# State-space layer: decay matrices of all tiles made in the preparation stage

**Profiler page.** The page is one execution under the profiler, slowest core; times in us unless marked ns, Lnnn a source line. Parts: engine busy times, 40 slices in busy tenths (PEclk is TensorE's granted clock), DMA queues, the critical chain, the costliest instruction groups (busy, mean ns, idle before and its releaser), DMA issues. The chain is left out here.

```text
span 1116.3 us, 12225 instructions
## 1 busy us (share of the span) xinstructions
PE 626.8 (56%) x3375; PEld 510.3 (46%) x3383; DVE 619.6 (56%) x1878; ACT 378.3 (34%) x1017; POOL 415.7 (37%) x448
## 2 busy tenths in 40 slices
PE   1941442888863226545621720494997334499975
PEld 1410432677762215444520300353875333399965
DVE  2587536888865303222237698523699735444433
ACT  3656342333425012222226210544111422155532
POOL 1015331555533233222225110314997220477731
PEclk9975655999986555566555765596999655599996
DMA  5600000000000035545520000000000010499944
GB/s 191 165 1 0 1 1 0 1 1 1 1 1 1 15 102 163 151 136 158 154 72 0 0 0 0 1 1 0 1 1 1 1 38 1 177 329 315 330 144 114
DMA packets 48291, 77.25 MB, mean 69 GB/s; under 512 B 5416, under 2 KB 29488, under 8 KB 48096
## 3 DMA queue, kind: packets, MB, share of 16 engines
q1 hardware_dynamic: 43088, 61.44, 18.1%
q0 software_dynamic: 4848, 10.75, 2.9%
q10 hardware_dynamic: 288, 4.28, 1.0%
HBM read 61.58 MB, written 14.87 MB: 68 GB/s over the span
## 5 line engine op out<-in xcount | busy, mean ns | idle before, releaser
L219 POOL TENSOR_TENSOR RSTD<-VPE,MHALF 128x4 f32<-128x4 f32 x72 | 82.0, 1139 | 293.0 <-DVE VPE L173 293.0
L255 PE MATMUL PS<-W,XNW 128*128 128x128 f32 x128 | 33.6, 414 | 191.8 <-ACT XNW L240 103.1
L255 PEld LDWEIGHTS PS<-W,XNW 128*128 128x128 f32 x128 | 22.0, 210 | 201.5 <-ACT XNW L240 191.0
L1957 DVE SCALAR_TENSOR_TENSOR x_GG<-PS,x_W,x_GE 128x128 f32<-128x128 f32 x156 | 44.0, 344 | 67.5 <-ACT x_GE L1923 67.5
L1879 PE MATMUL PS<-x_XT,x_W 128*128 128x128 f32 x624 | 78.8, 281 | 0.0
L1879 PEld LDWEIGHTS PS<-x_XT,x_W 128*128 128x128 f32 x624 | 75.5, 198 | 0.0
L1230 PE MATMUL PS<-W,m_XB 128*128 128x128 f32 x46 | 21.2, 461 | 95.4 <-DMA m_XB<-s_rows 59.9
L1305 DVE TENSOR_TENSOR m_EO<-PS,m_WE 128x128 f32<-128x128 f32 x46 | 13.4, 291 | 107.8 <-PE PS L1247 107.8
L240 ACT ACTIVATE XNW<-X,NMR,RSTD 128x128 f32<-128x128 f32 x128 | 52.7, 482 | 37.4 <-POOL NMR L221 37.4
L1637 POOL TENSOR_TENSOR h_PR<-h_QK 128x1024 f32<-128x1024 f32 x32 | 60.9, 1925 | 6.6 <-ACT h_QK L1608 6.6
L1577 PE MATMUL PS<-h_PR,W 128*128 128x256 f32 x256 | 61.4, 394 | 1.3 <-POOL h_PR L1637 1.3
(11 more groups left out here) (391 smaller groups left out, 1813.8 us busy)
## 6 DMA issues: line engine op xcount, KB each, us to landing
x_W<-in_l3w SPq DMA_DIRECT2D x39, 512.0 KB, 4.0
m_WE<-in_l1w SPq DMA_DIRECT2D x46, 321.0 KB, 3.2
x_W<-in_l3w SPq DMA_DIRECT2D x39, 260.0 KB, 5.3
W<-in_pack ACTq DMA_DIRECT2D x1, 3603.5 KB
b_rows<-ZERO SPq DMA_DIRECT2D x1, 2967.0 KB, 18.0
m_XB<-b_rows SPq DMA_DIRECT2D x23, 129.0 KB, 3.1
x_YR<-y_rows SPq DMA_DIRECT2D x8, 256.0 KB, 4.9
s_rows<-ZERO SPq DMA_DIRECT2D x1, 1518.0 KB, 7.9
```

The lines of the kernel that those rows point to most:

```text
L219: c.nc.gpsimd.tensor_tensor(c.RSTD[:, sl, :], c.VPE[:, sl, :], c.MHALF[:, 0:GT], ALU.pow).then_inc(c.rstd_ready, 1)
L255: last = c.nc.tensor.transpose(bank[:, P * j:P * j + P], c.XN[:, GT * g + j, :], c.w("ident"))
L1957: nc.vector.scalar_tensor_tensor(GG[i % 2][:, k, :], x1_bank[i % 2][:, NSL * k:NSL * k + NSL], W2[i % NB][:, KC * D + k:KC * D + k + 1], G ...
```

**Timings so far.**

| | us |
|---|---|
| time, median of 3 runs | 1114.08 (1113.71 to 1116.95) |
| profiled execution: its time, and the span of its profile | 1118.18, 1116.3 |
| preparation stage: last of its operations ends (VectorE, `COS`) | 185.2 |
| loop: start of its first matmul, and of its last L872 | 185.76, 320.7 |
| one step of the loop in its steady part (`GE` at 272.08, 280.36, 288.64) | 8.28 |
| 250 to 258 us, one step's worth: PE, DVE, ACT, POOL busy of 8.00 | 6.42, 7.10, 3.15, 4.25 |
| 162 to 186 us: PE, DVE, ACT, POOL busy of 24.00 | 0.24, 19.85, 5.50, 1.50 |
| granted TensorE clock, 162 to 186 and 250 to 258 us | 0.50, 1.00 |
| table load of ScalarE, at 162.58 us, between the exponentials and the sines | 1.28 |

**Reference program.**

```python
dt = softplus(proj[..., -N_HEADS:] + dt_bias)
alpha = exp(dt * -exp(A_log)); beta = 0.5 * dt * alpha; gamma = 0.5 * dt
theta = cumsum(dt, axis=1)[..., None] * inv_freq
Bm, Cm = _rope(Bm, theta), _rope(Cm, theta)
def step(h, inp):
    x_t, B_t, C_t, Bprev, xprev, a, bt, g = inp
    h = a[..., None, None] * h + bt[..., None, None] * einsum('bhn,bhp->bhnp', Bprev, xprev) \
        + g[..., None, None] * einsum('bhn,bhp->bhnp', B_t, x_t)
    y = einsum('bhn,bhnp->bhp', C_t, h)
    return (h, y)
...
y = y * silu(z)
return (y / sqrt(mean(y * y) + EPS) * norm_weight) @ W_out
```

**Patch.** The three parts of a decay matrix (`SL`, the matmuls into PSUM, the exponential) leave the loop and stand in the preparation stage as a loop over the 16 tiles. `ED` becomes one buffer of 16 tiles, 32 KB in each partition. `SL` has two buffers instead of one, and the matmuls alternate between PSUM banks 6 and 7. In each engine's order the new work comes: on GpSimd after the split of `NS`; on TensorE after the sums; on ScalarE after the small exponentials and before the sines. VectorE's order is unchanged; two of its copies signal TensorE and are no longer waited for. In the loop the scores are multiplied by `ED[:, t, :]`. The cut part of the diff takes the three semaphores out of the second block's list.

```diff
--- before.py
+++ after.py
@@ -539,6 +539,7 @@
         NS, WI = sb("s_NS", [P, 2, TOK], F32R), sb("s_WI", [P, 2, 1024], F32R)
         IDB, MKB = sb("s_IDB", [P, P], BF16), sb("s_MKB", [P, H1, P], BF16)
         SS, RR = sb("s_SS", [P, NT_TILES]), sb("s_RR", [P, NT_TILES])
+        ED = sb("s_ED", [P, NT_TILES, 512])
         with ExitStack() as ctx1:
             sb1 = lambda n, s, d=F32: ctx1.enter_context(nc.sbuf_tensor(n, s, d))
             sem1 = lambda n: ctx1.enter_context(signal(c, n))
@@ -546,6 +547,9 @@
             NEGA, CAR, TOTA, ET = sb1("s_NEGA", [P, H1]), sb1("s_CAR", [P, TH]), sb1("s_TOTA", [P, TH]), sb1("s_ET", [P, TH])
             TOT, CUM = sb1("s_TOT", [P, TH]), sb1("s_CUM", [P, TH])
             ANG, TURN = sb1("s_ANG", [P, TH, 32]), sb1("s_TURN", [P, TH, 32])
+            SL = [sb1(f"s_SL{i}", [P, H1, P]) for i in range(2)]
+            sl_ready, decay_made, decay_read, idb_ready = (sem1(n) for n in (
+                "sl_ready", "decay_made", "decay_read", "idb_ready"))
             dt_made, ab_ready, soft_ready, a_ready, dt_ready, sums_made = (sem1(n) for n in (
                 "dt_made", "ab_ready", "soft_ready", "a_ready", "dt_ready", "sums_made"))
             decay_ready, decays, ang_ready, sin_ready, ex_ready, wi_high, ns_high, split_low = (sem1(n) for n in (
@@ -563,6 +567,16 @@
                         mm(PS[1 + k][:, 0:TH], w(lhs), rhs[:, :], start=True, stop=True)
                     mm(PS[5][:, 0:TH], w("shift"), DT[:, :], start=True, stop=False)
                     mm(PS[5][:, 0:TH - H1], w("first"), DT[:, H1:TH], start=False, stop=True).then_inc(sums_made, 1)
+                    pe.wait_ge(idb_ready, 2)
+                    for t in range(NT_TILES):
+                        db = PS[6 + t % 2]
+                        pe.wait_ge(sl_ready, t + 1)
+                        if t >= 2:
+                            pe.wait_ge(decay_read, t - 1)
+                        mm(db[:, :], IDB[:, :], MKB[:, :, :], start=True, stop=False)
+                        for h in range(H1):
+                            last = mm(db[:, P * h:P * h + P], SL[t % 2][:, h, :], w("upper"), start=False, stop=h == H1 - 1)
+                        last.then_inc(decay_made, 1)
 
                 @block.scalar
                 def _(act):
@@ -579,6 +593,9 @@
                     nc.scalar.activation(EC[:, :], PS[3][:, 0:TH], ACT.Exp).then_inc(decays, 1)
                     nc.scalar.activation(ET[:, :], TOTA[:, :], ACT.Exp).then_inc(decays, 1)
                     nc.scalar.activation(WED[:, :], AB[:, :], ACT.Exp).then_inc(decays, 1)
+                    for t in range(NT_TILES):
+                        act.wait_ge(decay_made, t + 1)
+                        nc.scalar.activation(ED[:, t, :], PS[6 + t % 2][:, :], ACT.Exp).then_inc(decay_read, 1)
                     act.wait_ge(ang_ready, 1)
                     nc.scalar.activation(SIN[:, :, :], ANG[:, :, :].rearrange("p (t h) f -> p t (h f)", h=H1), ACT.Sin)\
                         .then_inc(sin_ready, 1)
@@ -595,12 +612,19 @@
                         pool.wait_ge(ns_high, g + 1)
                         nc.gpsimd.tensor_tensor(NS[:, 1, gs], NTI[:, gs], NS[:, 0, gs].bitcast(F32), ALU.subtract)\
                             .then_inc(split_low, 1)
+                    pool.wait_ge(dt_ready, 1)
+                    for t in range(NT_TILES):
+                        if t >= 2:
+                            pool.wait_ge(decay_made, t - 1)
+                        nc.gpsimd.tensor_tensor(SL[t % 2][:, :, :], rep(w("below"), H1),
+                                                DTA[:, H1 * t:H1 * t + H1].unsqueeze(2).to_broadcast([P, H1, P]),
+                                                ALU.mult).then_inc(sl_ready, 1)
 
                 @block.vector
                 def _(v):
                     tt, ts, stt = nc.vector.tensor_tensor, nc.vector.tensor_scalar, nc.vector.scalar_tensor_tensor
-                    dve.link(v, nc.vector.tensor_copy(IDB[:, :], w("ident")))
-                    dve.link(v, nc.vector.tensor_copy(MKB[:, :, :], rep(w("mask"), H1)))
+                    nc.vector.tensor_copy(IDB[:, :], w("ident")).then_inc(idb_ready, 1)
+                    nc.vector.tensor_copy(MKB[:, :, :], rep(w("mask"), H1)).then_inc(idb_ready, 1)
                     v.wait_ge(dt_made, 1)
                     th = lambda a: a[:, :].rearrange("p (t h) -> p t h", h=H1)
                     dve.link(v, tt(th(RAW), PS[0][:, 0:TH].rearrange("p (t h) -> p t h", h=H1),
@@ -655,23 +679,19 @@
             PR = sb1("s_PR", [P, 4, 256])
             R = two("s_R", [P, 2, H1, 2, 32])
             CS = sb1("s_CS", [P, H1, 64])
-            SL = sb1("s_SL", [P, H1, P])
             TB, TC = two("s_TB", [P, 512]), two("s_TC", [P, 256])
-            ED = two("s_ED", [P, 512])
             XW, XD = two("s_XW", [P, H1, 64]), two("s_XD", [P, H1, 64])
             CB, CC = sb1("s_CB", [P, H1, 64]), two("s_CC", [P, H1])
             GE, H = sb1("s_GE", [P, 512]), sb1("s_H", [P, 2, P])
             YG, SG, XC = two("s_YG", [P, 256]), sb1("s_SG", [P, 256]), sb1("s_XC", [P, 256])
             SQ = sb1("s_SQ", [P, 256])
...
-            zb, bb, db, tb, tcb, gb, yb, ob = PS[0], PS[1], PS[2], PS[3], PS[4], PS[5], PS[6], PS[7]
+            zb, bb, tb, tcb, gb, yb, ob = PS[0], PS[1], PS[3], PS[4], PS[5], PS[6], PS[7]
             BCV = bb[:, :].rearrange("p (c h e f) -> p (c h) e f", c=2, h=H1, e=2)
             rsel = lambda r, k: r[:, k, :, :, :].rearrange("p h e f -> p h (e f)")
             steps = range(NT_TILES + 2)
@@ -705,15 +725,6 @@
                                 last = mm(gb[:, P * h:P * h + P], TB[t % 2][r:r + 64, q:q + P],
                                           TB[t % 2][r:r + 64, 256 + q:256 + q + P], start=True, stop=True)
                             last.then_inc(g_made, 1)
-                        if i < NT_TILES:
-                            t = i
-                            pe.wait_ge(sl_ready, t + 1)
-                            if t:
-                                pe.wait_ge(decay_read, t)
-                            mm(db[:, :], IDB[:, :], MKB[:, :, :], start=True, stop=False)
-                            for h in range(H1):
-                                last = mm(db[:, P * h:P * h + P], SL[:, h, :], w("upper"), start=False, stop=h == H1 - 1)
-                            last.then_inc(decay_made, 1)
                         if 1 <= i <= NT_TILES:
                             t = i - 1
                             pe.wait_ge(ge_ready, t + 1)
@@ -774,10 +785,6 @@
                                 act.wait_ge(sg_ready, t - 1)
                             av(ZX[t % 2][:, :], zb[:, :], ACT.Copy).then_inc(zx_copied, 1)
                             av(TZ[t % 2][:, :], zb[:, 0:256], ACT.Tanh, scale=0.5).then_inc(tz_ready, 1)
-                            act.wait_ge(decay_made, t + 1)
-                            if t >= 2:
-                                act.wait_ge(ge_ready, t - 1)
-                            av(ED[t % 2][:, :], db[:, :], ACT.Exp).then_inc(decay_read, 1)
                             act.wait_ge(turned, t + 1)
                             if t >= 2:
                                 act.wait_ge(y_made, t - 1)
@@ -803,10 +810,6 @@
                     for i in steps:
                         if i < NT_TILES:
                             t, hs = i, slice(H1 * i, H1 * i + H1)
-                            if t:
-                                pool.wait_ge(decay_made, t)
-                            gt(SL[:, :, :], rep(w("below"), H1), DTA[:, hs].unsqueeze(2).to_broadcast([P, H1, P]),
-                               ALU.mult).then_inc(sl_ready, 1)
                             pool.wait_ge(prods_ready, t + 1)
                             if t >= 2:
                                 pool.wait_ge(y_made, t - 1)
@@ -850,10 +853,9 @@
                         if 1 <= i <= NT_TILES:
                             t = i - 1
                             v.wait_ge(g_made, t + 1)
-                            v.wait_ge(decay_read, t + 1)
                             if t:
                                 v.wait_ge(y_made, t)
-                            tt(GE[:, :], gb[:, :], ED[t % 2][:, :], ALU.mult).then_inc(ge_ready, 1)
+                            tt(GE[:, :], gb[:, :], ED[:, t, :], ALU.mult).then_inc(ge_ready, 1)
                             xh = ZX[t % 2][:, 256:512].rearrange("p (h n) -> p h n", h=H1)
                             v.wait_ge(zx_copied, t + 1)
                             dve.link(v, tt(XC[:, :].rearrange("p (h n) -> p h n", h=H1), xh,
```

More of the change, by code:

```diff
@@ L665, in l1_attn @@
             SQ = sb1("s_SQ", [P, 256])
-            (proj_made, zx_copied, tz_ready, prods_ready, rot_ready, cs_ready, sl_ready, decay_made, decay_read,
-             turned, turned_copied, g_made, ge_ready, xw_ready, y_made, y_read, h_ready, yg_ready, ss_ready,
```

(6 more changed lines are left out.)

**After the run.** Run time went up by 1.9%.

The changed kernel takes 1136.72 us (median of 4 runs, 1133.95 to 1140.76) against 1115.49 us: ratio 1.0194, 95% interval 1.0156 to 1.0232. It is slower by about 21 us.

A forecast was written before the change was run, and what follows sets the result against it. VectorE was taken to set the loop's pace, its angle chain and then ScalarE's sines to bound the preparation stage. Loop -12 us, stage +18 us, sum +6, less about 1 for first steps: 1119 us, range 1110 to 1127.

The forecast's parts named there:

- two large terms: Whole kernel: -12 us from the multiply leaving the loop, +18 us from the longer preparation stage.
- The preparation stage, +18 us: Preparation stage: multiplies colliding with VectorE's angle chain, then sines behind the exponentials, move its end from 185.2 to 203.5 us.
- The exclusion: Preparation stage: GpSimd's 16.6 us of multiplies and VectorE's 13 us chain exclude each other, so GpSimd ends near 193 us.
- The fear that TensorE would stay at the half clock there: Preparation stage: a clock of 0.50 through all 16 tiles would end the stage some 5 us later still.
- The loop, -12 us: Steady loop: taking GpSimd's multiply out frees 0.81 us in each of 15 steps, -12 us.
- Its mechanism: Steady loop: GpSimd's multiply and VectorE's L872 hold each other up; L872 takes 1.23 us beside it, 0.42 us without.
- The risk: Loop: with TensorE less busy its clock may fall, which adds to the time; no size given.
- First steps, -1 us: Start of the loop: shorter first steps take about 1 us off the sum.

**Why the prediction was wrong.**

The prediction was 1119 us with a range of 1110 to 1127; the change made the kernel 21 us slower, 1136.7 us. It had the sign, and one of its two large terms.

**The preparation stage, +18 us: the size and the path were right, the sum partly by luck.** The prediction let GpSimd's 16 multiplies and VectorE's angle chain exclude each other and put the sines behind the exponentials. It expected GpSimd's end at 193, the last exponential's at 195 and the stage's at 203.5 us. Measured were 193.4, 195.3 and 204.0 us, against 185.2 us before. The exclusion is real: GpSimd's multiply, 1.04 us alone, took up to 3.08 us beside a VectorE operation on two tensors, and with only two of the 16 multiplies made there the stage ended 10 us earlier. But it cost GpSimd less than the whole chain of 13 us: the multiplies were busy for 27.2 us, 10.6 more than 16 x 1.04. GpSimd's waits of some 3 us for TensorE, which the prediction had at nothing, made up for that. The Trainium skill's page "SBUF — State Buffer", section "SBUF: two separate sides", describes the port pair that VectorE and GpSimd share as an exclusive lock, taken by VectorE for operations with two inputs among others: the one who starts first holds it for the whole instruction, and bandwidth is not split. The traces agree that the two take turns. Three VectorE operations of 2.29 us and a multiply beside each took 9.10 us; 3 x (2.29 + 1.04) would be 10.0 us, so whole durations add up to a little too much. The fear that TensorE would stay at the half clock there, which would have cost 5 us more, didn't come true: a tile's eight fp32 matmuls took 1.91 and 1.84 us for the first two tiles and 1.05 us for most others. They fell back to 1.91 us for two tiles in the middle, where GpSimd set the pace.

**The loop, -12 us: this step failed.** It was read from steps at a granted clock of 1.00 and taken for granted in 15 steps at that clock. Its mechanism was right, and its count one too high: VectorE's slow operation takes 1.23 us in 14 steps and 0.42 us in the last two. With the multiply alone taken out of the loop of the kernel before, the steady steps fell from 8.28 to 7.48 us and the kernel took 0.9907 of its time, about 10 us less. But the change takes TensorE's decay matmuls out as well, 1.3 us of each step, in TensorE's slack. With them gone the granted clock fell from 0.96 to 0.80 over the loop. Steps at the half clock took up to 9.7 us and were set by TensorE, those at the full clock 7.4 us. The loop took 140.4 us where 139.2 had been: +1.1 us in place of -12.

**The cause in the loop, tested both ways.** With matmuls that nobody needs put back into the loop in the same place, the clock was 1.00 in the steady steps, each took 7.47 us, the loop 130.3 us, and the kernel was 14 us faster than the changed one (1.0066 against 1.0194 of the kernel before). With the decay work left out of both stages but for one tile, the clock was 0.83 and the loop took 138.8 us, so the dense matmuls ahead of the loop aren't what lowers it. The other two kernels without the matmuls in the loop show the same: with two of the multiplies in the preparation stage the loop took 144.6 us at a clock of 0.77, with the sines put first 139.4 us at 0.81. The Trainium skill's page "TensorE: Matmul & The Clock Gate", section "A second HAM failure mode: psum-queue depth-cycling", tells of a kernel whose short idle times between groups of matmuls make the clock swing between its two levels; the trace agrees, with idle times of at most 1.8 us between TensorE's groups in the steady steps and a clock that swings between 1.2 and 2.4 GHz. What isn't told apart is whether the clock wants more work in all or a shorter idle time: the matmuls put back did both, and the idle time ahead of the state's matmuls in a steady step fell from 1.7 to 0.6 us.

**The risk was named and not priced.** The prediction said that TensorE, less busy in the loop, might lose its clock there, and gave it no time. The trace of the kernel before had what it needed. Six projection matmuls, at the low clock and at the full one:

```profile
185.76 2.90 PE L691 MATMUL PS<-s_WI,s_NS 128*128 128x512 f32 x6 [24.52 <-PEq L553]
...
283.78 1.64 PE L691 MATMUL PS<-s_WI,s_NS 128*128 128x512 f32 x6
```

Of a step of 8.28 us TensorE waited 1.3 us for VectorE in most steps and gave 1.3 us to the decay matmuls, which leaves 5.7 us of other work at the full clock. With 2.90 us for 1.64 that work becomes up to 10 us at the half clock (an estimate), more than the 7.5 us hoped for. If half of the steps took 7.5 and half 10 us, the mean would be above the 8.28 us of before and nothing would be gained. So the loop's gain should have been put at anything from -12 to 0, and with the 18 us of the stage and the 5 us of a slow TensorE there the range should have reached 1114 + 18 + 5 = 1137 us. These lines tell what a fallen clock costs, not that it falls.

**First steps, -1 us: didn't come.** TensorE stood idle from 194.7 to 204.5 us while the sines were made, and its first six projection matmuls took 2.90 us, as before. The first multiply by a decay matrix came 12.7 us into the loop, 12.3 us before.

**The main cause** of the slower kernel is the preparation stage: 18.8 of the 19.9 us between the two profiles. With one decay matrix made there in place of 16, the loop began at 187.0 us instead of 204.5. Of the 18.8 us, 10 are GpSimd's multiplies and their collisions with VectorE; the other 9 were left when 14 of the 16 multiplies were left out, and by that trace they are exponentials behind the angles (5.8 us), the table load ahead of the sines (1.3 us) and later angles (1.8 us). Putting the sines first instead changed nothing (1.0196): then the exponentials stand behind them. What should have paid for most of it, 10 us in the loop, was lost to the clock.

**What to carry to other kernels.**

Work that TensorE and ScalarE do in a pipelined loop's slack is nearly free there: at the full clock a step took 7.48 us with the decay matmuls and exponentials and without the multiply, and 7.40 us with none of the three. In a stage of its own, between two points where all engines meet, that work and the multiplies cost 18.8 us. Before work is taken off TensorE's slack, see whether the step still fits at the half clock: if TensorE's remaining work there is longer than the step that is hoped for, the gain may be lost to a clock that falls. A gain read from a collision of VectorE and GpSimd must be set against the collisions in the place where the work goes.

**What the runs showed of the hardware that was not expected.**

The granted clock can fall in a loop that keeps TensorE busy for three quarters of the time: the changed kernel had it busy 6.27 and 6.19 of 8.00 us at a clock of 1.00 (234 to 250 us), and the clock was 0.79 in the 8 us behind. The kernel before, busy 6.42 of 8.00 us in a steady step, mostly kept it. So a lighter TensorE can be a slower one, and extra matmuls without a use shortened the loop from 140.4 to 130.3 us.
